# GroupNorm sums of a 16-image convolution chain, accumulated by TensorE in a PSUM bank

## The diff under test

The sums over the 24 rows are no longer made by VectorE. TensorE multiplies the whole picture, 256 columns (four rows) at a time, by the matrix of equal entries and accumulates six such matmuls in PSUM; in stage C it takes 128 columns at a time, twelve matmuls. The same follows for the squares. VectorE then reduces the two accumulated pieces of 256 (or 128) columns to 32 groups each. The tile `gn_red` and its semaphore are gone.

```diff
-    def pe_sum(self, pe, ps, np_, i):
-        pe.wait_ge(self.S.gn_reduced, i + 1)
-        ones = self.T.onesp if np_ == PP else self.T.onesg
-        return self.nc.tensor.matmul(ps[0:np_, :], ones[0:np_, 0:np_], self.red[0:np_, :], start=True, stop=True).then_inc(self.S.gn_summed, 1)
...
-    def dve_sums(self, dve, np_, xs, sq, i):
-        v = self.nc.vector
-        v.tensor_reduce(self.red[0:np_, 0:C], xs.rearrange("p j c -> p c j"), AX.X, ALU.add)
-        dve.wait_ge(self.S.gn_squared, i + 1)
-        v.tensor_reduce(self.red[0:np_, C:2 * C], sq.rearrange("p j c -> p c j"), AX.X, ALU.add).then_inc(self.S.gn_reduced, 1)
+    def pe_sums(self, pe, ps, np_, xs, sq, i, wide=False):
+
+        ones = (self.T.onesp if np_ == PP else self.T.onesg)[0:np_, 0:128 if wide else np_]
+        upto(pe, self.S.gn_var, i)
+        for n, src in enumerate((xs, sq)):
+            if n:
+                pe.wait_ge(self.S.gn_squared, i + 1)
+            out = ps[n]
+            rows = out.shape[1] // C
+            for j in range(0, NR, rows):
+                last = self.nc.tensor.matmul(out, ones, src[:, j:j + rows, :].rearrange("p j c -> p (j c)"), start=(j == 0), stop=(j + rows == NR))
+        last.then_inc(self.S.gn_summed, 1)
 
     def dve_var(self, dve, link, ps, np_, i):
...
-        link(v.tensor_reduce(ms, ps[0:np_, :].rearrange("p (g t) -> p g t", t=2), AX.X, ALU.add))
+        for n in range(2):
+            last = v.tensor_reduce(ms[:, NG * n:NG * n + NG], ps[n].rearrange("p (j g t) -> p g j t", t=2, g=NG), AX.XY, ALU.add)
+        link(last)
```

```diff
 # StageA.pe
+        if k < NI and p == 0:
+            pe.wait_ge((S.a_x_in0, S.a_x_in1)[k % 2], 80 * G + 16 + 32 * (k // 2 + 1))
+            gn.pe_sums(pe, self.psn, PP, self.xs[:, k % 2, :, :], self.sq[:, :, :], gn.use(G, 0, k))
...
 # StageC.pe
+        if 1 <= k <= NI and p == 3:
+            pe.wait_ge(S.c_x1, NI * G + k)
+            gn.pe_sums(pe, self.psn, PP, self.xs[:, (k - 1) % 2, :, :], self.sq[:, :, :], gn.use(G, 1, k - 1), wide=True)
...
 # StageD.pe
-            if k < P.n and p == 2:
-                gn.pe_sum(pe, self.psn, NH, gn.of(P, 0, k))
+            if k < P.n and p == 1:
+                sums()
...
 # StageF: the sums take the bank of the products (pb[2]); pe:
-        self.psn = pb[4][:, J * KK * 2:J * KK * 2 + 2 * C]
+        self.psn = [pb[2][0:NH, 256 * n:256 * n + 256] for n in range(2)]
...
+            if g == 0 and a:
+                pe.wait_ge(gn.S.gn_var, gn.of(P, P.n, a - 1) + 1)
...
+            if new:
+                pe.wait_ge(S.f_m_free, 3 * (P.base + a) + 3)
+                gn.pe_sums(pe, self.psn, NH, self.xs[:, a % 2, :, :], self.sq[:, :, :], gn.of(P, P.n, a))
             if old:
                 combine()
-            if new:
-                gn.pe_sum(pe, self.psn, NH, gn.of(P, P.n, a))
```

More of the change, by code:

```diff
@@ L399, in __init__ @@
         self.nc, self.T = nc, T
-        self.red = sb("red", [128, 2 * C])
         self.ms = sb("ms", [128, C])
@@ L406, in __init__ @@
         self.d = sb("d", [128, C])
-        self.S = sems(nc, ctx, "gn_squared gn_reduced gn_summed gn_var gn_std")
+        self.S = sems(nc, ctx, "gn_squared gn_summed gn_var gn_std")
     def use(self, G, stage, m):
@@ L417, in act_square @@
     def act_square(self, act, xs, sq, i):
-        upto(act, self.S.gn_reduced, i)
+        upto(act, self.S.gn_summed, i)
         self.nc.scalar.activation(sq, xs, ACT.Square).then_inc(self.S.gn_squared, 1)
@@ L423, in act_std @@
         self.nc.scalar.activation(self.rs[0:np_, :], self.m2[0:np_, :], ACT.Sqrt).then_inc(self.S.gn_std, 1)
-    def pe_sum(self, pe, ps, np_, i):
-        pe.wait_ge(self.S.gn_reduced, i + 1)
-        ones = self.T.onesp if np_ == PP else self.T.onesg
-        return self.nc.tensor.matmul(ps[0:np_, :], ones[0:np_, 0:np_], self.red[0:np_, :], start=True, stop=True).then_inc(self.S.gn_summed, 1)
-    def pe_sum_wide(self, pe, ps, i):
-        pe.wait_ge(self.S.gn_reduced, i + 1)
-        return self.nc.tensor.matmul(ps, self.T.onesp[:, :], self.red[0:PP, :], start=True, stop=True).then_inc(self.S.gn_summed, 1)
-    def dve_sums(self, dve, np_, xs, sq, i):
-        v = self.nc.vector
-        v.tensor_reduce(self.red[0:np_, 0:C], xs.rearrange("p j c -> p c j"), AX.X, ALU.add)
-        dve.wait_ge(self.S.gn_squared, i + 1)
-        v.tensor_reduce(self.red[0:np_, C:2 * C], sq.rearrange("p j c -> p c j"), AX.X, ALU.add).then_inc(self.S.gn_reduced, 1)
+    def pe_sums(self, pe, ps, np_, xs, sq, i, wide=False):
[9 more added lines that the diff above has]
+        last.then_inc(self.S.gn_summed, 1)
     def dve_var(self, dve, link, ps, np_, i):
@@ L541, in __init__ @@
         self.psc = bank(pb[3], PP, (8, C))
-        self.psn = pb[4][:, 0:2 * C]
+        self.psn = [pb[4][0:PP, 256 * n:256 * n + 256] for n in range(2)]
         self.xd = T.ins["x"].rearrange("b (r h) w c -> b h w r c", h=2)
@@ L638, in pe @@
                 last.then_inc(S.a_xt_full, 1)
-        if k < NI and p == 0:
-            gn.pe_sum(pe, self.psn, PP, gn.use(G, 0, k))
         if 1 <= k <= NI and p:
@@ L670, in dve @@
             dve.wait_ge(x_in[k % 2], 80 * G + 16 + 32 * (k // 2 + 1))
-            gn.dve_sums(dve, PP, self.xs[:, k % 2, :, :], self.sq[:, :, :], i)
             gn.dve_var(dve, link, self.psn, PP, i)
@@ L876, in __init__ @@
         self.psm = [bank(pb[2 + k], PP, (8, C)) for k in range(2)]
-        self.psw = pb[4]
-        self.psn = pb[4][:, 2 * C:4 * C]
+        self.psw = pb[4][:, 0:C]
+        self.psn = [pb[4][:, 256 + 128 * n:384 + 128 * n] for n in range(2)]
         lay = "b (r h w) c -> b h w r c"
@@ L924, in sp @@
                 sp.wait_ge(out[m % 2], 64 * G + 32)
-                sp.wait_ge(self.gn.S.gn_reduced, self.gn.use(G, 1, m) + 1)
+                sp.wait_ge(self.gn.S.gn_summed, self.gn.use(G, 1, m) + 1)
                 self.load_x(sp, G, m + 2)
@@ L951, in pe @@
                 last.then_inc(S.c_t_full, 1)
-        if k >= 2 and p == 0:
-            gn.pe_sum_wide(pe, self.psn, gn.use(G, 1, k - 2))
         if k < NI and p == 1:
@@ L957, in pe @@
                 pe.wait_ge(gn.S.gn_var, gn.use(G, 1, k - 2) + 1)
-            nc.tensor.matmul(self.psw[0:C + 1, 0:C], T.gw[:, k, :], T.wh[0:C, 0, :], start=True, stop=True).then_inc(S.c_gw, 1)
+            nc.tensor.matmul(self.psw[0:C + 1, :], T.gw[:, k, :], T.wh[0:C, 0, :], start=True, stop=True).then_inc(S.c_gw, 1)
             for g in range(6):
@@ L999, in act @@
             act.wait_ge(S.c_gw, NI * G + k + 1)
-            nc.scalar.activation(T.wh[C:C + 1, u, :], self.psw[C:C + 1, 0:C], ACT.Copy).then_inc(S.c_gwr, 1)
+            nc.scalar.activation(T.wh[C:C + 1, u, :], self.psw[C:C + 1, :], ACT.Copy).then_inc(S.c_gwr, 1)
             between()
@@ L1036, in dve @@
             if m:
-                dve.wait_ge(gn.S.gn_reduced, gn.use(G, 1, m - 1) + 1)
+                dve.wait_ge(gn.S.gn_summed, gn.use(G, 1, m - 1) + 1)
             for g in range(3):
@@ L1065, in dve @@
             v.tensor_tensor(self.xo[:, u, :, C], s2, self.rs[:, u, :], ALU.mult).then_inc(S.c_aug, 1)
-        if 1 <= k <= NI and p == 3:
-            gn.dve_sums(dve, PP, self.xs[:, (k - 1) % 2, :, :], self.sq[:, :, :], gn.use(G, 1, k - 1))
         if k >= 2 and p == 0:
@@ L1462, in __init__ @@
         self.pgt = pb[2][0:C, 256:256 + 4 * WIN].rearrange("p (a b k) -> p a b k", a=2, b=2)
-        self.psn = pb[4][:, 6 * C:8 * C]
+        self.psn = [pb[4][0:NH, 256 * n:256 * n + 256] for n in range(2)]
     def load_x(self, sp, i, m):
@@ L1560, in pe, with sums @@
             self.st.enter(pe, P.G, P.stage)
+        def sums():
+            pe.wait_ge(self.x_in[k % 2], 64 * (P.base // 2 + k // 2 + 1))
+            gn.pe_sums(pe, self.psn, NH, self.xs[k % 2][:, 3:NR + 3, :], self.sq, gn.of(P, 0, k))
         if k < 2 and p == 0:
-            gn.pe_sum(pe, self.psn, NH, gn.of(P, 0, k))
+            sums()
         if 0 <= m < P.n:
@@ L1639, in act @@
             if k < P.n:
-                act.wait_ge(gn.S.gn_reduced, gn.of(P, 0, k) + 1)
+                act.wait_ge(gn.S.gn_summed, gn.of(P, 0, k) + 1)
             act.wait_ge(S.d_bt, 8 * (i + 1))
@@ L1658, in dve @@
         xs = self.xs[k % 2]
-        def sums():
-            dve.wait_ge(self.x_in[k % 2], 64 * (P.base // 2 + k // 2 + 1))
-            gn.dve_sums(dve, NH, xs[:, 3:NR + 3, :], self.sq, gn.of(P, 0, k))
         def normalise():
             i = gn.of(P, 0, k)
+            dve.wait_ge(self.x_in[k % 2], 64 * (P.base // 2 + k // 2 + 1))
             gn.dve_scale(dve, link, NH, i)
@@ L1676, in dve @@
         if k < 2 and p == 0:
-            sums()
             gn.dve_var(dve, link, self.psn, NH, gn.of(P, 0, k))
@@ L1687, in dve @@
                     self.final(dve, P, m - 1)
-                if c == 3 and k < P.n:
-                    sums()
                 if c == 5 and k < P.n:
@@ L2052, in dve @@
             dve.sem_inc(S.f_x3, 1)
-            gn.dve_sums(dve, NH, xs, self.sq[:, :, :], gn.of(P, P.n, j))
```

## What the kernel has to compute

```python
def _gn(v, G=32, eps=1e-05):
    B_, H_, W_, C_ = v.shape
    g = v.reshape(B_, H_, W_, G, C_ // G)
    m = jnp.mean(g, axis=(1, 2, 4), keepdims=True)
    s = jnp.var(g, axis=(1, 2, 4), keepdims=True)
    return ((g - m) / jnp.sqrt(s + eps)).reshape(v.shape)

x = x + _L0_conv_ref(_gn(x), ...)   # focal modulation: three depthwise convolutions
x = x + _L1_conv_ref(_gn(x), ...)   # LayerNorm and two fp8 linear layers
x = x + _L2_conv_ref(_gn(x), ...)   # gated convolutions and a scan over 8 equal steps
x = x + _L3_conv_ref(_gn(x), ...)   # deformable 3 x 3 convolution
```

## Baseline

| what | value |
|---|---|
| time, median of three runs | 5312.95 us (5307.84 to 5313.27) |
| span of the profiled execution | 5309.0 us |
| PE busy | 2998.5 us (56%) |
| DVE busy | 3307.6 us (62%) |
| ACT busy | 1725.4 us (32%) |
| POOL busy | 2858.2 us (54%) |
| chain that ended last, by engine | POOL 13%, DVE 9%, PE 8%, issue 5%, ACT 3%, DMA 3% |
| chain, gathers (line 2171) | 13% |
| chain, sums over rows (lines 436 and 438) | 0.7% and 0.7% |

### Profiler output for the unedited kernel

The page is one execution under the profiler, slowest core; times in us unless marked ns, Lnnn a source line. Parts: engine busy times, 40 slices in busy tenths (PEclk is TensorE's granted clock), DMA queues, the critical chain, the costliest instruction groups (busy, mean ns, idle before and its releaser), DMA issues. The chain is left out here.

```text
span 5309.0 us, 92989 instructions
## 1 busy us (share of the span) xinstructions
PE 2998.5 (56%) x39574; PEld 2620.4 (49%) x39574; DVE 3307.6 (62%) x4087; ACT 1725.4 (32%) x3209; POOL 2858.2 (54%) x2614
## 2 busy tenths in 40 slices
PE   2873235659644466579644476489644563563323
PEld 2872135549533365469533465379533452453222
DVE  4357853575688756666689656665788655454333
ACT  1223434722234246422334246322333251240000
POOL 1000000375566666665576665765667666777776
PEclk9975655669767666759667766669666765655555
DMA  6541174558633576659533656569433756654333
GB/s 167 118 85 27 29 138 133 150 144 190 144 90 107 143 188 180 166 134 193 132 85 107 171 157 197 155 147 206 117 105 97 186 165 179 180 144 125 101 105 93
DMA packets 776761, 727.31 MB, mean 137 GB/s; under 512 B 575243, under 2 KB 677035, under 8 KB 771915
## 3 DMA queue, kind: packets, MB, share of 16 engines
q1 hardware_dynamic: 651931, 381.46, 31.2%
q0 software_dynamic: 124416, 339.90, 22.3%
HBM read 601.34 MB, written 136.73 MB: 139 GB/s over the span
## 5 line engine op out<-in xcount | busy, mean ns | idle before, releaser
L2171 POOL DMA_INDIRECT e_gb<-corner_table,e_idx x2592 | 2843.6, 1097 | 2431.4 <-DMA e_cws<-cw_all 1032.1
L2233 DVE TENSOR_TENSOR e_vw<-e_gb,e_pc 128x1024 f32<-128x1024 f32 x576 | 775.4, 1374 | 683.0 <-DMA e_gb<-corner_table,e_idx 658.0
L2199 PE MATMUL e_pv<-shifts,e_vw 128*128 128x128 f32 x2744 | 553.4, 373 | 378.5 <-DVE e_vw L2240 378.5
L2199 PEld LDWEIGHTS e_pv<-shifts,e_vw 128*128 128x128 f32 x2744 | 456.9, 195 | 412.5 <-DVE e_vw L2240 389.9
L488 PE MATMUL e_pw<-wk,e_vt 128*64 128x64 f32 (+1 forms) x2880 | 333.6, 290 | 462.9 <-DVE e_xr L2251 256.4
L488 PEld LDWEIGHTS e_pw<-wk,e_vt 128*64 128x64 f32 (+1 forms) x2880 | 286.8, 197 | 528.1 <-issue 292.0
L2209 ACT ACTIVATE e_vt<-e_pv 128x512 f32<-128x512 f32 x288 | 183.9, 638 | 801.3 <-PE e_pw L2199 792.4
L502 PE MATMUL b_p<-b_x,b_tt 100*100 100x96 f32 x4096 | 375.5, 251 | 2.0 <-ACT b_x L815 2.0
L502 PEld LDWEIGHTS b_p<-b_x,b_tt 100*100 100x100 f32 x4096 | 370.3, 169 | 2.4 <-issue 1.6
L489 PE MATMUL e_pw<-wk,e_vt 128*64 128x64 f32 (+1 forms) x2880 | 334.9, 291 | 0.0
L2240 DVE TENSOR_TENSOR e_vw<-e_vw 128x1152 f32<-128x1152 f32 x233 | 328.2, 1409 | 8.0
(11 more groups left out here) (310 smaller groups left out, 7070.2 us busy)
## 6 DMA issues: line engine op xcount, KB each, us to landing
e_gb<-corner_table,e_idx POOLq DMA_INDIRECT x2592
d_px<-x_halo SPq DMA_DIRECT2D x32, 1152.0 KB
corner_table<-f_xn SPq DMA_DIRECT2D x128, 288.0 KB
b_tt<-zl_copies SPq DMA_DIRECT2D x128, 273.0 KB, 4.7
b_tt<-zl_copies SPq DMA_DIRECT2D x128, 195.0 KB
f_xall<-xpad SPq DMA_DIRECT2D x10, 2400.0 KB
x_halo<-d_xo SPq DMA_DIRECT2D x128, 144.0 KB
d_wd<-wd_rows SPq DMA_DIRECT2D x8, 1890.0 KB
```

The lines of the kernel that those rows point to most:

```text
L2171: nc.gpsimd.indirect_dma_start(self.gb[k][:, 4 * q:4 * q + 4, :].rearrange("p a c -> p (a c)"), None, T.table[m], off)\
L2199: last = nc.tensor.matmul(dst, vw[:, a, 2 * q:2 * q + nq, :].rearrange("p k c -> p (k c)"), T.ident[:, :], start=(a == 0), stop=(a == n - ...
L2233: v.tensor_tensor(dst, self.gb[k][:, 4 * k0:4 * k1, :].rearrange("p (k a) c -> p k a c", a=4), bc(w, [128, k1 - k0, 4, C], 3), ALU.mult).t ...
```

## Expected

Stages set the pace until about 4400 us, then a tail of gathers; 32 us a group gained over three and a half groups, 112 us, less a fifth, 90 us, gave 5223 us, range 5150 to 5300 us.

## Measured

The kernel now needs 0.54% less time.

The changed kernel takes 5286.55 us (median), the kernel before 5310.91 us. The ratio is 0.9946, with a 95% interval from 0.9925 to 0.9966. So the change makes the kernel faster by about 0.5%, where 5223 us (ratio 0.983) had been forecast. One of the eight executions of the changed kernel was a slow one of 8968.6 us; the ratio is that of the other seven, with a median of 5282.73 us.

The account below looks back on a forecast made before the run.

Parts of the forecast that it names:

- VectorE's share: VectorE at 64 GroupNorms: 352 us of reductions removed, about 0.6 us net added each by two reductions of 256 columns.
- TensorE's share: TensorE's added sums: 3072 float32 columns at 1.84 ns a column, 5.65 us a use, 362 us in all.
- A and C: Stages A and C: sums beside VectorE's normalising gain 14 us a group in A; about 2.5 us an image, 8 in C.
- F: Stage F: sums and weighting, formerly one after the other, now run side by side, gaining 3 us an image, 12 a group.
- D: Stage D: the two heads are even; later images put sums between convolutions, costing 2 us a group.
- The gathers: Gathers of tiles: the tail is not shortened, and late tiles take a fifth off 112 us, leaving 90 us.
- The other side: TensorE's 362 us land ahead of work awaiting TensorE, against 240 us off the chain: near 5435 us; chance of slower 0.13.

## Looking back

### Why the prediction was right in its direction and wrong in its size

The main cause of the measured outcome: TensorE's sums pay in stages A and C and cost in D and F, so most of the gain is given back. With TensorE's sums in A and C alone the kernel took 5245.29 us, 1.19% less than the kernel before; with them in D and F alone 5359.12 us, 0.84% more; with all four, 0.54% less. The change was forecast to gain in F as well.

- **VectorE's share: right.** The prediction had 352 us of reductions go and 0.6 us come back at each of 64 GroupNorms; VectorE's busy time fell by 314 us, and each of the new reductions of 256 columns took about 0.42 us.
- **TensorE's share: too small in all, and near for one use only by luck.** The prediction had 5.65 us for the sums of one GroupNorm, 362 us in all, from the 1.84 ns a column of float32 transposes at the low clock (granted clock 0.50). At that clock a column of the sums costs about twice as much: 1536 columns took 5.49 us, 3.6 ns a column. The 5.65 us happen to be near what the sums of one GroupNorm take at the high clock, 5.4 us at 1.00. Some took TensorE up to 11.0 us, and all 64 took 453 us. That its busy time rose by only 266 us has another reason: 42 us of old matmuls went, and its other work became 145 us shorter while its mean granted clock rose from 0.680 to 0.716 (the mean tile transpose, for one, fell from 373 to 357 ns).
- **A and C: the mechanism right, the size in part luck.** The prediction had 22 us a group, 77 us in three and a half groups. With A and C alone on TensorE, four groups gained 1, 19, 29 and 31 us up to the end of C; the sum of 80 us meets the forecast, the first group does not. The profiled execution was 74 us shorter, the median 61 us. In A the sums are done while VectorE still normalises the image before: the 6.3 us between the normalisation and the variance are gone.
- **F: the step that failed.** The prediction said that "both run side by side, 3 us an image, 12 us" gained a group, TensorE summing while VectorE weights a tile. But the tile is also TensorE's work. Between the finished picture and the variance, TensorE's fixed order has the tile's products and transposes first; only then do the sums begin, both halves in a row, 5.7 us, none under the squaring. VectorE, which had summed while TensorE did the tile, now waits for it, 97.9 us in 13 waits, where it had waited 10.7 us for the old matmul. Added up over all 16 images, the way from the squaring's start to the variance grew from 226 to 254 us (starts of the squaring and of the multiplication behind the reduction, read from the two traces). With VectorE's sums back in F alone the kernel took 5269.11 us, and the ratio to the kernel before went from 0.9946 to 0.9919: F cost some 14 us (0.27%, give or take 0.25%) where 42 us (12 us in three and a half groups) were to be gained.
- **D: under-sized, and the wrong half of it.** The prediction called the heads even and charged 2 us a group (7 us in all) to the later images. It is the heads that cost: added up over all ten, from the squaring's start to the variance, 72 us before and 90 us after. With VectorE's sums at the heads and TensorE's at the six later images (and VectorE's in F), the kernel took 5241.4 us (ratio 0.986, against 0.9919 with TensorE's at the heads too), as fast as without TensorE's sums in D at all (0.9881, intervals overlap). At eight heads TensorE waits for the picture at a granted clock of 0.50 to 0.58 and takes 4.6 to 5.4 us for the first half of its sums, which takes 2.75 us at the high clock; they make 12 of the 18 us. At the other two the sums stand behind a tile's transposes; they make 6 us. That the clock is the cause at the eight is worked out from these durations; no run changed the clock alone.
- **The gathers: not shown to cost.** The prediction took off a fifth for tiles that come late. With A and C alone on TensorE, 72 of the 80 us gained were still there at the last sum and 74 us at the end of the trace: at most a tenth was lost on the way, and none in the tail. What kept the gain small was D and F.
- **The other side** that the prediction named, TensorE's time ahead of work that waits for TensorE, is what happened in F and at the heads of D, without the whole being slower.

The Trainium skill's page "VectorE: DVE Perf Modes" (Rules for kernel authors) calls `tensor_reduce` the slowest operation of that engine and advises to consider restructuring where it is on the hot path. The trace agrees in so far as a reduction of 1536 columns took 2.75 us where a multiplication of as many took 1.76 us; the runs here add that taking it off paid in A and C and cost in D and F.

What remains open: the share of the place and of the clock in F. With TensorE's sums ahead of the tile the kernel took 5267.14 us, a ratio of 0.9927 against 0.9946 with them behind it, which is within the intervals. There VectorE waited 54 us less for the sums and 37 us more for a tile's transposes; the sums ran at a lower clock too (0.64 against 0.92 at one image), so place and clock were not separated. At the heads of D the times show 31 us, give or take 13 us, where the way to the variance grew by 18 us; the rest is not accounted for.

### What to carry to other kernels

Moving work from a busy engine to one less busy by the averages is decided stage by stage: ask in each stage what the receiving engine does between the moment when the data is ready and the moment when the result is wanted. Where it is free (A), the work disappears from the path; where it has other links of the same chain in its order (F), work that two engines did side by side becomes a sum. And at a stage head the receiver may have been waiting; here the first matmuls of eight such heads ran at the low clock and took 4.6 to 5.4 us instead of 2.75 us.

### What the runs showed of the hardware

The price of the same 12 float32 matmuls of 256 columns depended on what TensorE had done before them. Behind a tile's work they took 5.7 us at a granted clock of 0.92; between the transposes and the tile in F 8.3 us at 0.64; at a head of D, after 17.89 us of idleness at 0.50, 7.3 us with the clock rising, and single records of 634 to 741 ns became 379 ns:

```profile
L434 PE MATMUL d_p<-d_xs,onesg x12: 379/634/741, 2983.6 to 2987.9; 96*96 96x256 f32 x12
L434 PE MATMUL d_p<-region,onesg x12: 379/379/379, 2988.1 to 2990.5; 96*96 96x256 f32 x12
```

The two ends of the price are seen in two windows of the changed kernel, half of the sums of a GroupNorm in C at 0.50 (1536 columns, 5.49 us) and all of one in A at 1.00 (3072 columns, 5.4 us):

```profile
386.60:392.10 5.50, 5.49 (x26) 5.19 (x24) 4.92 (x7) 1.60 (x2) 0.00 (x0) 0.50 0.30 71
3453.10:3458.50 5.40, 5.40 (x28) 3.92 (x24) 5.20 (x9) 1.94 (x3) 4.66 (x3) 1.00 0.24 73
```

At 0.50, 1.2 GHz, that is 3.6 ns a column. It is about twice the 1.84 ns of the float32 transposes of 100 columns in the kernel before (4.42 us for 24), which ran at the same granted clock:

```profile
3769.20:3773.70 4.50, 4.50 (x26) 3.36 (x28) 4.29 (x9) 2.77 (x7) 3.50 (x4) 0.50 0.40 119
```

Each of these matmuls leaves two records in the trace, each transpose one.

The Trainium skill's page "TensorE: Matmul & The Clock Gate" (Part 1, What's actually happening) says that the array's clock idles at 1.2 GHz and that activity releases it to 2.4 GHz. The trace agrees: 0.50 while idle at the head, and the mean clock rose to 0.716 with more work for TensorE. It was not expected that TensorE's other work would become 145 us shorter, so that of 453 us of sums only 266 us showed in its busy time.
